# Paired maxima over two PSUM banks, a division shared by VectorE and GpSimd, and a reordered prologue

## The diff under test

VectorE's maximum now covers banks 5 and 6 in one instruction, so a batch has 6 of them in place of 12. VectorE's shuffle of the sums follows the third pair of the next batch's maxima, its reciprocal the fifth; the product with the inverse is an instruction of GpSimd, placed among its key casts. The residual's bias is added in four chunks. In the prologue the first norm moves from VectorE to ScalarE, the self attention's bias is added by VectorE in place of a matmul for two of the four chunks, the split of the key and value weights comes earlier, and the order of the other steps is different. GpSimd's loop over batches is unrolled.

```diff
-                if not (is_int(b) and b >= B - 2):
+                if b < B - 2:
                     t_high(b + 2, par)
                     t_low(b + 2, par)
                     key_half(b + 2, par, 0)
                     query_half(b + 2, par)
                     key_half(b + 2, par, 1)
+                    if b:
+                        divide(b - 1)
                     key_half(b + 2, par, 2)
                     query_copy(b + 2, par)
...
+            def divide(b):
+
+                pool.wait_ge(inv_ready, b + 1)
+                T(qo[:, b, 0:PAIR], o_raw[:, 0:PAIR], inverse[:, :], mul).then_inc(ctx_done, 1)
...
-            def maximum(b, k):
-
-                dve.wait_ge(max_mm, b * MAXES + (k + 1))
-                r, st = divmod(k, STRIPS)
-                V.tensor_reduce(out=part_max[0:PAIR, st, r:r + 1], in_=bank[M_BANKS[k]][0:PAIR, 0:KW],
-                                axis=AX.X, op=ALU.max).then_inc(max_read, 1)
+            def maximum(b, j):
+
+                dve.wait_ge(max_mm, b * MAXES + (2 * j + 2))
+                r, st = divmod(2 * j, STRIPS)
+                V.tensor_reduce(out=part_max[0:PAIR, st:st + 2, r], in_=psum[0:PAIR, 5:7, 0:KW], axis=AX.X, op=ALU.max).then_inc(max_read, 1)
...
-            def divide(b):
+            def gather_sums(b):
 
                 dve.wait_ge(o_copied, b + 1)
                 V.stream_shuffle(sums[:, :], o_raw[:, :], own_sums).then_inc(sums_ready, 1)
+
+            def invert_sums(b):
+
                 dve.wait_ge(sums_ready, b + 1)
+                if b:
+                    dve.wait_ge(ctx_done, b)
                 V.reciprocal(inverse[:, :], sums[:, :]).then_inc(inv_ready, 1)
-                dve.wait_ge(inv_ready, b + 1)
-                V.tensor_tensor(one(qo, b)[:, 0:PAIR], o_raw[:, 0:PAIR], inverse[:, :], mul).then_inc(ctx_done, 1)
 
             def sequence(b, par):
-                more = not is_int(b, B - 1)
+                more = b < B - 1
+                for j in range(PAIRS):
+                    if more:
+                        maximum(b + 1, j)
+                    if b and j == 2:
+                        gather_sums(b - 1)
+                    if b and j == 4:
+                        invert_sums(b - 1)
                 if more:
-                    for k in range(MAXES):
-                        maximum(b + 1, k)
                     shift(b + 1, 1 - par)
-                if not is_int(b, 0):
-                    divide(b - 1)
...
+            def first_norm(c):
+
+                normalise(LN_ONE, c, lambda t, i: z_tm[0:TP, t, :], z_tm)
```

More of the change, by code:

```diff
@@ L309, in flamingo_block @@
         MAXES = STRIPS * GROUPS
+        PAIRS = MAXES // 2
         @block.sync
@@ L417, in _, with residual_bias @@
             t_high(0, 0)
+            t_low(0, 0)
             scale(LN_IN, 2)
-            t_low(0, 0)
+            scale(LN_ONE, 0)
             scale(LN_IN, 3)
-            scale(LN_ONE, 0)
+            scale(LN_ONE, 1)
+            key_half(0, 0, 0)
+            key_half(0, 0, 1)
             t_high(1, 1)
-            key_half(0, 0, 0)
-            scale(LN_ONE, 1)
             query_half(0, 0)
+            query_copy(0, 0)
+            query_copy(1, 1)
+            key_half(0, 0, 2)
+            scale(LN_ONE, 2)
             query_half(1, 1)
-            scale(LN_ONE, 2)
-            key_half(0, 0, 1)
-            key_half(0, 0, 2)
             t_low(1, 1)
             scale(LN_ONE, 3)
-            query_copy(0, 0)
-            query_copy(1, 1)
             for r in range(GROUPS):
                 key_half(1, 1, r)
[L437 to L441, removed]
+            def residual_bias(c):
+                if c == 0:
+                    pool.wait_ge(rows_gated, 1)
+                    pool.wait_ge(normed[LN_IN], CHUNKS)
+                T(x_tm[0:TP, chunk(c), :], x_tm[0:TP, chunk(c), :], b3_row[0:TP, None, :].to_broadcast([TP, CT, P]), add).then_inc(x_biased, 1)
+            def divide(b):
+                pool.wait_ge(inv_ready, b + 1)
+                T(qo[:, b, 0:PAIR], o_raw[:, 0:PAIR], inverse[:, :], mul).then_inc(ctx_done, 1)
             def split_piece(l, k):
@@ L478, in sequence @@
                     key_half(b + 2, par, 1)
+                    if b:
+                        divide(b - 1)
                     key_half(b + 2, par, 2)
                     query_copy(b + 2, par)
-                if is_int(b, 1):
-                    residual_bias()
-                if is_int(b) and b >= B - 2:
+                    if b < 2:
+                        residual_bias(b)
+                else:
                     if b == B - 2:
                         split_ready(0)
-                    for k in range(EXPERTS):
-                        split_piece(0, EXPERTS * (b - (B - 2)) + k)
-            seq_pairs(pool, sequence)
+                    at = EXPERTS * (b - (B - 2))
+                    for k in range(at, at + EXPERTS - 1):
+                        split_piece(0, k)
+                    divide(b - 1)
+                    split_piece(0, at + EXPERTS - 1)
+                    residual_bias(b - (B - 2) + 2)
+            for b in range(B):
+                sequence(b, b % 2)
+            divide(B - 1)
             TS = nc.gpsimd.tensor_scalar
@@ L639, in _ @@
             turned(0)
-            input_norm(2)
             turned(1)
[L642 to L645, removed]
             act.wait_ge(fold_loaded, 16 * len(fold_loads))
             nc.scalar.activation(gates, gates, ACT.Tanh).then_inc(gates_done, 1)
+            key_copy(0, 0, 0, 1)
+            input_norm(2)
+            key_copy(0, 0, 1, 2)
+            first_norm(0)
+            turned(2)
             value_copy(0, 0, 0, 1)
+            first_norm(1)
+            input_norm(3)
             act.wait_ge(bq_scaled, 1)
             query_columns(0)
+            key_copy(0, 0, 2, 3)
+            turned(3)
             value_copy(0, 0, 1, 2)
-            turned(3)
+            first_norm(2)
             value_copy(0, 0, 2, 3)
             query_columns(1)
+            first_norm(3)
             key_copy(1, 1, 0, 1)
@@ L793, in variances, with input_statistics @@
                 V.tensor_scalar(ln_var[0:TP, *at], mv[0:TP, :, 1], EPS, None, add).then_inc(var_ready[k], 1)
-            for c in range(CHUNKS):
+            def input_statistics(c):
                 dve.wait_ge(x_loaded[c], 16)
                 variances(LN_IN, c, lambda t, i: x_tm[0:TP, t, :])
+            input_statistics(0)
+            input_statistics(1)
+            input_statistics(2)
             dve.wait_ge(fold_loaded, 16 * len(fold_loads))
+            kv = squares_s[:, 5:7, :]
+            step(V.tensor_scalar(kv, kv, WS, None, mul))
+            step(V.tensor_copy(kv_hi[:], kv))
+            V.tensor_tensor(kv_lo[:], kv, kv_hi[:], sub).then_inc(kv_split, 1)
             dve.wait_ge(folds_mm, 1)
@@ L809, in _ @@
             V.tensor_tensor(rw_lo[:], rw_s, rw_hi[:], sub).then_inc(folds_done, 1)
[L810 to L813, removed]
             dve.wait_ge(folds_done, 2)
-            def maximum(b, k):
-                dve.wait_ge(max_mm, b * MAXES + (k + 1))
-                r, st = divmod(k, STRIPS)
-                V.tensor_reduce(out=part_max[0:PAIR, st, r:r + 1], in_=bank[M_BANKS[k]][0:PAIR, 0:KW],
-                                axis=AX.X, op=ALU.max).then_inc(max_read, 1)
+            input_statistics(3)
+            def maximum(b, j):
+                dve.wait_ge(max_mm, b * MAXES + (2 * j + 2))
+                r, st = divmod(2 * j, STRIPS)
+                V.tensor_reduce(out=part_max[0:PAIR, st:st + 2, r], in_=psum[0:PAIR, 5:7, 0:KW], axis=AX.X, op=ALU.max).then_inc(max_read, 1)
             def shift(b, par):
-                dve.wait_ge(max_read, b * MAXES + MAXES)
+                dve.wait_ge(max_read, b * PAIRS + PAIRS)
                 V.tensor_reduce(out=neg_max[0:PAIR, :], in_=part_max[0:PAIR, :, :], axis=AX.X, op=ALU.max, negate=True).then_inc(neg_found, 1)
@@ L845, in attended, with first_statistics @@
             def attended(c):
+                z = z_tm[0:TP, chunk(c), :]
+                dve.wait_ge(normed[LN_IN], c + 1)
+                if c < 2:
+                    step(V.tensor_tensor(z, y_tm[0:TP, chunk(c), :], sa_bias[0:TP, None, :].to_broadcast([TP, CT, P]), add))
                 dve.wait_ge(sa_mm, c + 1)
-                dve.wait_ge(normed[LN_IN], c + 1)
-                V.tensor_tensor(z_tm[0:TP, chunk(c), :], tiles_of(1), y_tm[0:TP, chunk(c), :], add).then_inc(sa_added, 1)
+                V.tensor_tensor(z, tiles_of(1), z if c < 2 else y_tm[0:TP, chunk(c), :], add).then_inc(sa_added, 1)
+            def first_statistics(c):
                 dve.wait_ge(sa_added, c + 1)
                 variances(LN_ONE, c, lambda t, i: z_tm[0:TP, t, :])
[L853 to L859, removed]
             def first_gained(c):
@@ L864, in first_gained @@
                 V.tensor_scalar(f_t[:, c * CW:(c + 1) * CW], bank[2][:, 0:CW], ln1_s[:, 0:1], ln1_s[:, 1:2], mul, add).then_inc(z_tr_evac, 1)
```

(74 more changed lines are left out.)

## What the kernel has to compute

```python
y = layernorm(x)
x1 = ln1(y + (y @ wv_sa.T + bv_sa) @ wo_sa.T + bo_sa)
a = softmax(qh @ kh.T / sqrt(16))        # 56 x 1500 for each head
ca = (a @ vh) @ wo.T + bo
x2 = ln2(x1 + ca)
t = ln3(x2 + relu(x2 @ l1.T + b) @ l2.T + b)
x = x + tanh(g0) * t
x = x + tanh(g1) * four_layers_of_top2_of_4_experts(layernorm(x))
```

## Where the time went without the edit

| what | value |
|---|---|
| median of three runs | 929.4 us |
| profiled execution, its own time | 931.61 us |
| its span | 929.8 us |
| mean granted TensorE clock | 0.987 of full speed |
| busy PE / DVE / ACT / POOL | 93 / 73 / 62 / 63% of the span |
| chain that ended last | PE 67%, DVE 22%, ACT 4%, POOL 3% |
| PE busy between 20 and 60 us | 34.40 of 40 us |
| PE busy between 100 and 200 us | 97.31 of 100 us |
| DVE maxima, L820 | 384 x 672 ns, 101.1 us idle before them |
| POOL key casts, L404 | 96 x 1021 ns, 170.4 us idle before them |

### Profiler output for the unedited kernel

How to read it: one execution, slowest core, us unless ns; L and a number is a source line. 1 busy time by engine, 2 the same in 40 slices (tenths; PEclk the granted TensorE clock), 3 DMA queues, 4 the chain that set the end, 5 groups by cost and what they waited for, 6 DMA issues and landing times.

```text
span 929.8 us, 36961 instructions
## 1 busy us (share of the span) xinstructions
PE 861.2 (93%) x16192; PEld 630.8 (68%) x16192; DVE 674.3 (73%) x1429; ACT 577.7 (62%) x771; POOL 588.7 (63%) x843
## 2 busy tenths in 40 slices
PE   5899999999999999999987767999999999999997
PEld 3457667667667667766763335877778878877876
DVE  6867777777777777777773746688878887888665
ACT  3355665655655665666653546777677767777774
POOL 7447655655755655655682456988878887886110
PEclk9899999999999999999999989999999999999999
DMA  8011222122122122112011000010101010000000
GB/s 289 34 36 37 69 70 69 38 69 69 37 70 70 36 70 70 42 64 69 4 49 47 1 1 1 2 47 0 47 1 48 0 47 2 2 0 2 12 11 20
DMA packets 10349, 38.33 MB, mean 41 GB/s; under 512 B 1112, under 2 KB 4824, under 8 KB 9184
## 3 DMA queue, kind: packets, MB, share of 16 engines
q1 hardware_dynamic: 9776, 35.39, 11.2%
q10 hardware_dynamic: 432, 0.81, 0.3%
HBM read 35.28 MB, written 0.92 MB: 39 GB/s over the span
## 4 chain that ended last, share of the span: by engine, by line
PE 67%; DVE 22%; ACT 4%; POOL 3%; issue 3%; DMA 1%; SPq 0%; POOLq 0%; DVEq 0%; ACTq 0%
PE psum L1109 60%; DVE part_max L820 8%; PE psum L1216 4%; DVE qo L912 3%; DVE inverse L910 3%; PE psum L1193 2%; ACT q_region L742 1%; DVE q_region L1032 1%; ACT q_region L747 1%; DVE sums L908 1%; DMA x_tm<-in_x 1%; DVE stats L786 1%; ACT q_region L668 1%; PE psum L1405 1%; DVE shift L830 1%
## 5 line engine op out<-in xcount | busy, mean ns | idle before, releaser
L820 DVE TENSOR_REDUCE part_max<-psum 112x1 f32<-112x500 f32 x384 | 242.3, 672 | 101.1 <-PE psum L1109 101.0
L404 POOL TENSOR_TENSOR q_region<-q_region,ones 128x500 f16<-128x500 f32 x96 | 98.0, 1021 | 170.4 <-ACT q_region L610 170.0
L1032 DVE TENSOR_TENSOR q_region<-q_region 128x1792 f16<-128x1792 f32 x64 | 136.4, 2131 | 81.0 <-ACT q_region L747 80.9
L668 ACT ACTIVATE q_region<-psum 125x1792 f32<-125x1792 f32 x96 | 159.7, 1664 | 48.9 <-PE psum L1109 48.9
L742 ACT ACTIVATE q_region<-psum,b_fold 128x448 f32<-128x448 f32 x256 | 145.4, 633 | 70.5 <-PE psum L1109 69.1
L1109 PE MATMUL psum<-q_region 128*112 128x128 f16 (+2 forms) x1920 | 168.5, 246 | 0.0
L1109 PEld LDWEIGHTS psum<-q_region 128*112 128x112 f16 (+1 forms) x1920 | 128.3, 124 | 31.3 <-issue 0.8
L747 ACT CAST q_region<-q_region 128x1792 f16<-128x1792 f32 x64 | 107.9, 1686 | 2.0
L1109 PEld LDWEIGHTS psum<-q,q_region 32*125 32x125 f32 x3072 | 105.1, 184 | 0.2
L1109 PE MATMUL psum<-q,q_region 32*125 32x112 f32 x3072 | 104.5, 268 | 0.0
L1216 PE MATMUL psum<-q_region 125*32 125x56 f32 x6144 | 102.2, 215 | 1.9 <-issue 1.1
(11 more groups left out here) (178 smaller groups left out, 1675.2 us busy)
## 6 DMA issues: line engine op xcount, KB each, us to landing
t<-in_ctx_t SPq DMA_DIRECT2D x32, 750.0 KB, 4.4
w_raw<-in_w SPq DMA_DIRECT2D x8, 1024.0 KB, 4.9
x_tm<-in_x SPq DMA_DIRECT2D x4, 224.0 KB, 6.7
out<-x_tm SPq DMA_DIRECT2D x4, 224.0 KB, 2.5
squares_s<-in_squares ACTq DMA_DIRECT2D x1, 576.0 KB, 5.0
dense_s<-in_dense SPq DMA_DIRECT2D x1, 512.0 KB, 11.2
rows_s<-in_rows ACTq DMA_DIRECT2D x1, 201.0 KB, 7.2
b_raw<-in_b SPq DMA_DIRECT2D x8, 2.0 KB
```

The costliest lines, as they stand in the source:

```text
L404: T(k16[par][:, keys], k32[par][:, keys], ones32[:, 0:1].to_broadcast([P, KW]), mul).then_inc(k16_done, 1)
L668: nc.scalar.activation(probs[ring][0:KP, :, :], psum[0:KP, 0:STRIPS, 0:QW], ACT.Exp).then_inc(prob_done, 1)
L820: V.tensor_reduce(out=part_max[0:PAIR, st, r:r + 1], in_=bank[M_BANKS[k]][0:PAIR, 0:KW], axis=AX.X, op=ALU.max).then_inc(max_read, 1)
L1032: V.tensor_tensor(h_lo[par], h32[par], h_hi[par], sub).then_inc(hlo_done, 1)
```

## A guess before measuring

In the 31 steady attention batches TensorE was taken as the limit, VectorE close behind. The sum was 929.4 - 12.4 (division) - 2 (paired maxima, net of the reciprocal) - 3 (prologue) = 912 us, range 903 to 925.

## Measured

Change in run time: -1.8%.

The changed kernel takes 913.75 us, the median of four runs (911.2 to 914.57), against 929.71 us for the kernel before on the same chip (929.2 to 930.44). The ratio is 0.9822, with a 95% interval of 0.9807 to 0.9838. The profiled execution after the change took 913.32 us with a span of 910.9 us.

The account below looks back on a forecast made before the run.

Parts of the forecast that it names:

- The division delays the first pair: Between steady batches, removing three divide instructions from VectorE lets the first pair end about 210.1; 0.4 us a batch, 12.4 us.
- The shuffle and the reciprocal just about fit between later pairs: VectorE waits 0.51 us before most pairs, 0.87 before the last; 0.27 and 0.86 us fit, perhaps 0.1 us lost.
- One instruction for two maxima saves 0.1 us of 1.26, and 2 us in all: On VectorE, one maximum over two banks saves one fixed cost, 0.1 us of 1.26; 2 us net of the reciprocal.
- GpSimd has idle time, so its product there is hidden: GpSimd waited over 170 us in all for keys, so the product with the inverse costs nothing there.
- The prologue saves 3 us, the tail nothing: Prologue, TensorE busy 34.40 of 40 us between 20 and 60 us: 3 us saved; tail at zero.
- A two-bank maximum could cost more than two single ones: Strongest way to slower: 1.6 us for 1.26, five pairs a batch each losing 0.3 us, about 960 us; slower 0.11.

## Afterwards

### Why the prediction was right, and which sizes were off

The main cause of the measured gain (929.71 to 913.75 us, ratio 0.9822) is that VectorE's division no longer stands between a batch's shift and the first maxima of the next batch. With that alone the steady period, from one batch to the next, fell from 13.789 to 13.468 us, which over 31 periods is 10.0 us. The division was long enough to be in the way because its product, 0.265 us of work, took 1.14 us behind GpSimd's key casts. The paired maxima add 0.10 us a batch to the gain (13.368 us with both), 3.0 us in all. The rest, 4.3 us in the profiled spans, is the prologue, and about 1.3 us is the residual bias cut into chunks. The profiled spans differ by 18.9 us, the medians of the runs by 16.0.

- *The division delays the first pair; without it the pair ends 1.65 us after its matmuls, and 0.4 us a batch goes, 12.4 us in all.* The mechanism held. The pair now ends at 213.24 for matmuls issued at 211.60, 1.64 us. The size was too large: from the first pair's matmuls to the second's it is 1.72 us where it was 2.05, 0.33 us, and the division moved alone gave 0.32 us a period. The prediction let TensorE go on as soon as the pair was read; TensorE's own work between the two pairs now sets that time, since its last value tile goes out 0.15 us before the pair and no idle wait is shown. The trace before the change had that limit in it: there the last value tile was issued at 210.01, so with the same 0.15 us the pair could follow at 210.16, 0.34 us ahead of the 210.50 at which it came.
- *The shuffle and the reciprocal just about fit between later pairs.* They did: with the division moved alone the reciprocal ends at 203.52 and the last pair starts at 203.64 without a wait. The 0.1 us feared there was not lost.
- *One instruction for two maxima saves 0.1 us of 1.26, and 2 us in all.* It saves 0.06: the instruction takes 1.20 us, the two took 1.26. Yet it was worth 3.0 us with the division moved, and 0.15 us a period, 4.7 us over 31 periods, with the division left in place; that kernel took 925.79 us against 931.13. With the division moved, the matmuls of the next pair come 0.03 us sooner behind the third, the fourth and the last pair of a batch and 0.01 us sooner behind the first; the second and the fifth pair had slack. TensorE shows no idle wait on the maxima in these batches, and still it went on only 0.06 us after the third and the fourth pair were read.
- *GpSimd has idle time, so its product there is hidden.* This was true in the steady batches only: with the product on VectorE or on GpSimd the period is 13.467 and 13.468 us. Early in the batches GpSimd was late once, for it added the residual bias to all tokens in one instruction of 4.5 us ahead of a batch's context, and TensorE waited for that context: 1.40 us before the change, 2.0 us with the division moved alone, and there TensorE then ran at a granted clock of 0.50 from 95 to 97 us. The four periods behind the first shift took 58.3 us with the product on GpSimd and 56.9 with it on VectorE, the single bias standing in both; with paired maxima and the product on GpSimd they took 58.2 us with the single bias and 54.5 with it in chunks. A total of idle time over the whole span, which the prediction used, does not show such a stretch.
- *The prologue saves 3 us, the tail nothing.* The prologue saved 4.3 us in the profiled spans. VectorE's norm of one chunk had taken 5.56 us for four instructions, beside GpSimd's casts; TensorE stood idle for 3.59 us and then ran from 40 to 46 us at a granted clock of 0.50, its 1.2 GHz level. The new order has TensorE busy there at a granted clock of 1.00. The tail gave 0.4 us.
- *A two-bank maximum could cost more than two single ones (about 960 us).* It did not: 1.20 us.

That the total, 912 us, came so close is in part luck. The two terms that were too small (prologue, pairs) and the one left out (bias in chunks) roughly made up for the division's, and the medians differ by less than the profiled spans. The chance of 0.84 for "faster" deserves a word as well: the gain is clear of the spread of the runs, but at 1.8% it is small, as the prediction's own 1.9% was.

What the prediction had wrong about the mechanism is what the product's 1.14 us was: run ahead of GpSimd's key casts, the same instruction takes 0.265 us. Moving the shuffle and the reciprocal would have been enough to free the place behind the shift; sending the product to GpSimd brought no more. With the product left on VectorE the kernel took 921.42 us, ratio 0.9891 (0.9861 to 0.9922); with it on GpSimd 925.92 us, ratio 0.9941 (0.9917 to 0.9964), the single bias standing in both.

Two things stay open. The time from the last batch's maximum to the end varied between 446.5 and 452.0 us over the seven profiled kernels. All of that lies ahead of VectorE's first instruction on 128x1792 in the expert layers, which comes 86.9 to 92.3 us after that maximum; from there to the end it is 359.4 to 359.9 us in every kernel. TensorE's granted clock over the first 100 us goes with it: 0.93 in the kernel with the shortest end, 0.86 and 0.85 in the two with the longest. It does not explain all, since two kernels at 0.90 differ by 2.8 us, and why the clock differed there is not shown. And the prologue's parts (the norm on ScalarE, the earlier weight split, the other order) were not run one by one.

### What to carry to other kernels

When an engine that is far from full stands in the chain of waits once a round, find what it does right before the instruction that the busiest engine waits for, and move that between instructions ahead of which it idles anyway; the gain ends where the busiest engine's own work fills the gap. Before such a piece is handed to another engine, compare its duration with the same instruction elsewhere in the trace (here 0.275 us in the last batch against 1.14 in the others): if most of it is a wait, moving it in time may do as much. And check the first rounds apart from the steady ones, since a helper engine with a large total of idle time can still be late there, and one long wait of TensorE can be followed by work at half the clock.

### What the runs showed of the hardware that was not expected

- A VectorE product of two 128x112 f32 tensors took 0.265 us ahead of GpSimd's casts and 1.14 us when a cast was under way at its start; it then ended 0.13 us after the cast. The profile shows the wait as part of the instruction's duration, not as idle time before it.
- VectorE's scale and shift of 112x128 f32 from SBUF with per-partition operands took 0.332 to 4.79 us, the same instruction in one prologue. The longest started at 33.28, while GpSimd was at its casts, and ended at 38.07, 0.08 us after GpSimd's low half of the context. The line's instructions in the kernel before (duration ns min/median/max):

```profile
L857 DVE TENSOR_SCALAR z_tm<-z_tm,ln_scale,ln_shift x16: 332/338/4790, 25.3 to 48.4; 112x128 f32<-112x128 f32 x16
```

- One maximum over two PSUM banks, 112x1000 f32, took 1.20 us and started 0.44 to 0.48 us after its two matmuls were issued together. The first of two single-bank maxima started 0.41 to 0.45 us after them, so waiting for both matmuls cost about 0.03 us.
- After an idle wait of 2.09 us TensorE worked without a gap from 95 to 98 us at a granted clock of 0.50. In the kernel before, after 1.40 us idle at the same place, the clock stayed at 1.00.
